# Relative logits of an attention row as four 64x64 tiles in two PSUM banks, with TensorE's other work dealt out over the slots in half products

## The chip, the cores and the metric

The kernel runs on one core of a Trainium2 chip. The metric is the time of one execution on the device in microseconds (us), as the median of several runs. One of the executions was recorded by the hardware profiler; all rows shown below come from that one.

## What is computed

The input is 8 images of 256 channels and 64x64 pixels, in float32. A halo attention comes first, then a recurrent network.

```
q  = wq @ ln_c(x);  k, v = wkv @ ln_c(x)        # 8 heads of 32 channels
# per block of 8x8 pixels: 64 queries against a window of 14x14 = 196 keys
attn = q * SCALE @ k.T + bias(q, height_rel, width_rel)
attn = softmax(mask(attn))
x  = x + w_out @ (attn @ v) + b_out
t  = tokens(x)
t  = t + recurrent(ln_t(t), U, V, b)            # gates i, c, o over 4096 steps
```

The bias is the part that the change concerns. For each query it is a dot product with one row of `height_rel` for the key's row in the window, and one with a row of `width_rel` for the key's column. These products are the relative logits.

## The kernel before

The attention is done in 64 rows; a row is a strip of 8 lines of pixels of one image, with 8 blocks and 8 heads. A row is worked in 8 units `u`; a unit is two blocks and four heads. On TensorE each unit is a slot with this order: `turn_next` (line 572: transposes of the probabilities of the unit two slots back), then some other work, then `scores` of this unit (562), then `weigh_next` (590: probabilities times values of the unit two slots back). All queues are in program order, written out by hand, and semaphores hold them together.

The chain of one unit runs over four engines. `scores` writes one pair of PSUM banks, which all units share. VectorE takes the row maximum (`largest`, 991), ScalarE the exponentials with their sums (`weigh`, 848), VectorE the reciprocal of the sums (`invert_sums`, 997), GpSimd multiplies (`divide_probs`, 1241), and two slots later TensorE transposes. The next unit's `scores` waits for the exponentials of this one, as the banks are shared; `turn_probs` waits for the product of GpSimd.

The other work of TensorE in row `n` belongs to other rows. `after` is the next row and `ahead` the one behind it, `far` the third; `before` and `past` are the last two rows and `late` the one ahead of them. `keys`, `values` and `queries` (492, 513) are the projections of `ahead`, into the banks MISC_A and MISC_B. `output` (492) is the projection of the row `before`. `mean1`, `var1`, `spread1` (441, 446, 453) normalise `far`, and `mean2`, `var2`, `spread2` normalise rows that are finished; both use the bank STAT_BANK. `relate` (538, 542) makes the relative logits of `after`.

`relate` runs twice a row, for even and for odd blocks, each time into MISC_A. Its stationary operand is 128 rows by 64 columns; as the weights of the four heads form a block diagonal, half of these rows are zeros. VectorE moves the result into the augmented queries with four `place_relative` operations (982) for each of the two. The next row's `scores` multiplies these with rows of ones in the keys, so that the bias comes out of the same product as the logits.

One queue, that of SyncE (SP), issues all transfers in order. For a row it issues the load of x, the store of the sum, the store of the keys, their load with the halo, the store of the values, 16 loads of the values with the halo, the load of the residual, and the store of the normalised row (which waits for `scale2`, line 970). `store_keys` and `store_values` wait for ScalarE's evictions (811, 816), and each load waits for the store ahead of it.

The recurrent stage begins when the attention has ended, at about 2737 us in the recorded execution, and lasts to the end.

Of the kernel before, what the change touches and what calls it, by code (L numbers as in the profile page):

```python
# [75 lines left out]
def metaformer(nc, x, wq, wk, wv, wo, b_out, rel_y, rel_x, U, V, bias, ident_d, mean_d, onehot_d, mask_d, out):  # L76
    ctx = ExitStack()
    with ctx:
# [38 lines left out]
        xn = carve(G, BAND)  # L117
# [4 lines left out]
        rely = carve(BLK, P)  # L122
        relx = carve(2, BLK, P)
        mask = carve(ROWS, NB)
        ident = carve(P)
        mean_w = carve(P)
        x_r = [carve(G, BAND) for _ in range(2)]
# [7 lines left out]
        xs = carve(BAND)  # L135
# [300 lines left out]
        def _(pe):  # L436
# [19 lines left out]
            def mean1(n):  # L456

                pe.wait_ge(xs1_ready, count(n, 1, 1))
                await_(pe, xn_ready, count(n, 1))
                await_(pe, tn_ready, count(n, 1, -5))  # L460
                mean_of(xs).then_inc(mean1_ready, 1)

            def mean2(n):
                pe.wait_ge(xs2_ready, count(n, 1, 1))
                await_(pe, xc1_ready, count(n, 1, 6), ROWS)
                await_(pe, tn_ready, count(n, 1))
                mean_of(xs).then_inc(mean2_ready, 1)
# [22 lines left out]
            def project(bank, w, m, rhs):  # L490
                for kt in range(G):
                    last = mm(ps[:, bank, :], w[:, kt, m * P:(m + 1) * P], rhs(kt), start=(kt == 0), stop=(kt == G - 1))  # L492
                return last

            def keys(n, m):

                if m == 0:
                    pe.wait_ge(xn_ready, count(n, 1, 1))
                    await_(pe, t_ready, count(n, 2, -6))
                else:  # L500
                    pe.wait_ge(k_evac, count(n, 2, 1))
                project(MISC_B, w_k, m, lambda kt: xn[:, kt, :]).then_inc(k_ready, 1)

            def values(n, i):

                if i == 0:
                    await_(pe, r_evac, count(n, HEADS, -(HEADS // 2)))
                else:
                    pe.wait_ge(k_evac, count(n, 2, 2))
                for s in range(2):  # L510
                    t = 2 * i + s
                    for kt in range(G):
                        last = mm(ps[:, (MISC_A, MISC_B)[i], C * s:C * s + C], xn[:, kt, P * t:P * t + P], w_v[:, kt, :],
                                  start=(s == 0 and kt == 0), stop=(s == 1 and kt == G - 1), skip_group_check=True)
                last.then_inc(v_ready, 1)

            def queries(n, m):
                pe.wait_ge(v_evac, count(n, 2, m + 1))
                if m == 0:
                    await_(pe, r_evac, count(n, HEADS))  # L520
                else:
                    await_(pe, t_ready, count(n, 2, -5))
                project((MISC_A, MISC_B)[m], w_q, m, lambda kt: xn[:, kt, :]).then_inc(q_ready, 1)

            def relate(n, odd, ahead=True):

                if odd == 0:
                    pe.wait_ge(q_evac, count(n, 2, 2))
                else:
                    pe.wait_ge(r_evac, count(n, HEADS, HEADS // 2))  # L530
                    if ahead:
                        await_(pe, v_evac, count(n, 2, 3), 2 * ROWS)
                qv = q_b[n[1] % 2].rearrange("p g (o r c x) -> p g o r c x", o=2, r=BLK, c=BLK)
                rv = ps[:, MISC_A, :].rearrange("p (g r c x) -> p g r c x", g=G, r=BLK, c=BLK)
                halves = (slice(0, P // 2), slice(P // 2, P))
                for y in range(BLK):
                    for cols in halves:
                        mm(rv[cols, :, y, :, :], rely[:, y, cols], qv[:, :, odd, y, :, :], start=(y == 0), stop=False,
                           skip_group_check=True)
                for c in range(BLK):  # L540
                    for cols in halves:
                        last = mm(rv[cols, :, :, c, :], relx[:, odd, c, cols], qv[:, :, odd, :, c, :], start=False,  # L542
# [53 lines left out]
            def output(n, m):  # L596

                if m == 0:
                    pe.wait_ge(o_evac, count(n, DUOS, DUOS))
                    await_(pe, v_evac, count(n, 2, 8), 2 * ROWS)  # L600
                else:
                    pe.wait_ge(t_ready, count(n, 2, 1))
                    await_(pe, q_evac, count(n, 2, 8), 2 * ROWS)
                project(MISC_B, w_o, m, lambda kt: o_b[n[1] % 2][:, kt, :].rearrange("p (x r c) -> p r x c", x=NB, r=BLK))\
# [14 lines left out]
            def first_part(n):  # L619

                before, past, late = row(n, -1), row(n, -2), row(n, -3)
                after, ahead, far = row(n, 1), row(n, 2), row(n, 3)
                turn_next(n, 0)
                if exists(late):
                    spread2(late)
                if exists(after):
                    relate(after, 0)
# [4 lines left out]
                if exists(far):  # L632
                    mean1(far)
                if exists(ahead):
                    keys(ahead, 0)
                scores(n, 1)
# [3 lines left out]
                if exists(ahead):  # L640
                    keys(ahead, 1)
                    values(ahead, 0)
# [3 lines left out]
                turn_next(n, 3)  # L646
                if exists(past):
                    mean2(past)
                if exists(ahead):
                    values(ahead, 1)  # L650
# [4 lines left out]
                if exists(after):  # L655
                    relate(after, 1)
# [3 lines left out]
                turn_next(n, 5)  # L660
                if exists(far):
# [3 lines left out]
                if exists(before):  # L665
                    output(before, 0)
# [3 lines left out]
                turn_next(n, 6)  # L670
                if exists(ahead):
                    queries(ahead, 0)
                    queries(ahead, 1)
            def last_part(n):
                before, far = row(n, -1), row(n, 3)
# [756 lines left out]
```

## Time and profile before

| what | value |
|---|---|
| median of 3 runs | 4363.6 us (4363.17 to 4368.56) |
| the recorded execution | 4365.64 us |
| its span, first to last instruction | 4363.9 us |
| TensorE busy | 4289.0 us, 98% of the span |
| VectorE, ScalarE, GpSimd busy | 55%, 61%, 41% |
| mean granted clock of TensorE | 0.993 of full speed |

The difference of 1.7 us between the recorded execution's time and its span lies outside of the instructions. The page is read from the span's start; a row of the attention is found by the 8 starts of line 562 in it.

### The profile page before, as it was taken

To read this page: it belongs to the slowest core of one execution; us is meant where nothing else is said; L and a number is where in the kernel's file an instruction comes from. 1 tells how busy PE (TensorE), PEld (TensorE's weight loads), DVE (VectorE), ACT (ScalarE), POOL (GpSimd) and SP (SyncE) were. 2 spreads that over 40 slices of the span, in tenths; PEclk is the share of its full clock that TensorE was granted. 3 is DMA by queue.
4 is the path that set the end of the run, shared out by engine and by line. 5 is a ranking of instruction groups with operands and counts; after the bars stand their busy time and mean duration, and the time that the engine had idled before them with its cause. 6 is when DMAs were issued, how large, how long until landed. Compare 5 with 4: busy or idle time off the path is not lost. (4 is left out here: it accounts for less than half of the span.)

```text
span 4363.9 us, 137536 instructions
## 1 busy us (share of the span) xinstructions
PE 4289.0 (98%) x52160; PEld 3383.7 (78%) x52160; DVE 2391.4 (55%) x4057; ACT 2666.2 (61%) x7799; POOL 1792.8 (41%) x1165
## 2 busy tenths in 40 slices
PE   7999999999999999999999998999999999999998
PEld 5667766777667667776676775899999999999997
DVE  4666666666666666666666665333333333333333
ACT  4777777777777777777777775344444444444443
POOL 3555555555555555555555554101222222222221
PEclk9999999999999999999999999999999999999999
DMA  5455555555555555555555554401022022022000
GB/s 162 125 140 133 144 138 136 140 135 139 142 133 145 131 143 142 134 140 142 132 146 134 139 132 135 137 0 77 0 115 115 0 115 115 0 115 87 28 38 39
DMA packets 737115, 485.24 MB, mean 111 GB/s; under 512 B 548842, under 2 KB 682730, under 8 KB 733036
## 3 DMA queue, kind: packets, MB, share of 16 engines
q1 hardware_dynamic: 736748, 479.46, 39.8%
q8 instruction: 339, 5.55, 0.5%
q14 instruction: 28, 0.23, 0.0%
HBM read 310.79 MB, written 168.57 MB: 110 GB/s over the span
## 5 line engine op out<-in xcount | busy, mean ns | idle before, releaser
L848 ACT ACTIVATE arena<-ps,arena 128x196 f32<-128x196 f32 x2048 | 840.0, 422 | 728.0 <-PE ps L572 541.6
L1241 POOL TENSOR_TENSOR arena<-arena 128x784 f32<-128x784 f32 x512 | 764.3, 1493 | 1213.4 <-DVE arena L997 1210.6
L916 ACT ACTIVATE arena<-ps,gate_bias 128x128 f32<-128x128 f32 x1824 | 569.2, 363 | 869.5 <-PE ps L761 869.5
L761 PEld LDWEIGHTS ps<-arena 128*128 128x128 f32 x7296 | 862.6, 192 | 17.7 <-DVE arena L1144 1.8
L761 PE MATMUL ps<-arena 128*128 128x128 f32 x7296 | 864.0, 275 | 1.9 <-DVE arena L1144 1.6
L752 PE MATMUL ps<-arena 128*128 128x256 f32 x3648 | 840.6, 381 | 4.0 <-issue 4.0
L752 PEld LDWEIGHTS ps<-arena 128*128 128x128 f32 x3648 | 673.3, 191 | 82.4 <-issue 4.3
L991 DVE TENSOR_REDUCE arena<-ps 128x4 f32<-128x784 f32 x512 | 499.1, 975 | 434.5 <-PE ps L562 429.4
L492 PE MATMUL ps<-arena 128*128 128x512 f32 x1536 | 726.3, 603 | 2.0 <-DVE arena L965 1.4
L838 ACT ACTIVATE arena<-arena 32x512 f32<-32x512 f32 x512 | 582.2, 1137 | 9.7
L1136 DVE TENSOR_TENSOR arena<-arena 128x256 f32<-128x256 f32 x304 | 129.4, 426 | 836.5 <-ACT arena L916 836.5
L572 PE MATMUL ps<-arena 128*98 128x128 f32 x4096 | 557.2, 279 | 4.6 <-POOL arena L1241 4.1
L1301 POOL TENSOR_TENSOR arena<-arena 128x1024 f32<-128x1024 f32 x64 | 189.8, 2966 | 874.6 <-DVE arena L1144 874.6
L562 PEld LDWEIGHTS ps<-arena 64*64 64x64 f32 x8192 | 264.2, 132 | 269.3 <-issue 247.7
L562 PE MATMUL ps<-arena 64*64 64x196 f32 x8192 | 458.8, 339 | 11.9 <-ACT arena L848 11.9
L492 PEld LDWEIGHTS ps<-arena 128*128 128x128 f32 x1536 | 275.0, 193 | 251.2 <-issue 248.9
L572 PEld LDWEIGHTS ps<-arena 128*98 128x98 f32 x4096 | 428.0, 128 | 53.5 <-POOL arena L1241 6.6
L848 ACT ACTIVATION_READ_ACCUMULATOR arena<-ps,arena 128x1 f32 x2048 | 416.2, 203 | 0.0
L1002 DVE COPY arena<-ps 98x512 f32<-98x512 f32 x512 | 352.9, 689 | 112.1 <-PE ps L572 108.2
L982 DVE TENSOR_TENSOR arena<-ps,arena 32x512 f32<-32x512 f32 x512 | 352.0, 687 | 60.4 <-PE ps L542 46.3
L590 PEld LDWEIGHTS ps<-arena 98*32 98x32 f32 x16384 | 253.2, 110 | 153.4 <-issue 147.2
L590 PE MATMUL ps<-arena 98*32 98x64 f32 x16384 | 336.0, 223 | 7.1 <-DMA arena<-v_scratch 4.3
(70 smaller groups left out, 4230.6 us busy)
## 6 DMA issues: line engine op xcount, KB each, us to landing
arena<-v_scratch SPq DMA_DIRECT2D x1024, 98.0 KB
arena<-in_x SPq DMA_DIRECT2D x128, 512.0 KB, 4.3
arena<-k_scratch SPq DMA_DIRECT2D x256, 225.5 KB
arena<-tn_scratch SPq DMA_DIRECT2D x9, 4096.0 KB, 21.4
k_scratch<-arena SPq DMA_DIRECT2D x64, 512.0 KB, 3.7
v_scratch<-arena SPq DMA_DIRECT2D x64, 512.0 KB, 5.0
t_scratch<-arena SPq DMA_DIRECT2D x256, 128.0 KB, 4.4
tn_scratch<-arena SPq DMA_DIRECT2D x256, 128.0 KB, 3.2
```

The lines of the kernel that those rows point to most:

```text
L492: last = mm(ps[:, bank, :], w[:, kt, m * P:(m + 1) * P], rhs(kt), start=(kt == 0), stop=(kt == G - 1))
L562: last = mm(ps[Q * par:Q * par + Q, S_BANK + hl, 256 * a:256 * a + KEYS], q_a[n[1] % 2][dims, pair, i, Q * hl:Q * hl + Q], keys_of(k_line[ ...
L572: last = nc.tensor.transpose(ps[0:KH, PT_BANK + kh, P * s:P * s + P], probs[u % BUFS][:, s, KH * kh:KH * kh + KH], ident)
L590: last = mm(ps[D * j:D * j + D, O_BANK, lo:lo + Q], v_t[n[1] % 2][0:KH, 2 * duo + par, kh, D * h:D * h + D], p_t[u % 2][0:KH, kh, slot, Q ...
L752: mm(dst[:, m], w_u[:, k, kt, P * m:P * m + P], src[:, kt], start=(m == 0 and kt == 0), stop=False, skip_group_check=True)
L761: last = mm(ps[:, 3 * (r // 2 % 2) + k, lo:lo + COLS], w_h[:, k, kt, P * m:P * m + P], prev[:, kt, :], start=False, stop=(m == G - 1 and k ...
L838: copy(dst.rearrange("p (x o) q -> p o x q", o=2), q_b[n[1] % 2][lo:lo + D, g, :].rearrange("p (o q x) -> p o x q", q=Q, o=2), ACT.Copy)\
L848: last = copy(probs[u % BUFS][:, s, :], ps[:, S_BANK + s // 2, 256 * (s % 2):256 * (s % 2) + KEYS], ACT.Exp, bias=nmx[u % BUFS][:, s:s + 1 ...
L916: last = nc.scalar.activation(gate[k][:, COLS * m:COLS * m + COLS], ps[:, 3 * (r // 2 % 2) + k, COLS * (G * (r % 2) + m):COLS * (G * (r % ...
L991: nc.vector.tensor_reduce(nmx[u % BUFS], s, AX_X, ALU.max, negate=True).then_inc(mx_ready, 1)
L1002: cp(p_t[u % 2][0:KH, 1].rearrange("p l q -> p (l q)"), ps[0:KH, PT_BANK + 1, :]).then_inc(pt1_evac, 1)
L1241: nc.gpsimd.tensor_tensor(probs[u % BUFS], probs[u % BUFS], rc[u % BUFS].unsqueeze(2).to_broadcast([P, HPG, KEYS]), ALU.mult)\
```

## The change

`relate` runs once a row, in slot 0. It uses only the blocks of the weights that are not zero: four tiles of 64 rows by 64 columns, for two pairs of heads and for even and odd blocks. The pair of heads chooses the bank, MISC_A or STAT_BANK; even or odd chooses the partitions. The weight tables shrink to half their columns. The number of instructions is the same, 64 a row.

As STAT_BANK is now used by `relate` too, `mean1` waits until all eight `place_relative` operations have read it. `xn`, the normalised input, gets two buffers.

The slots get this other work: 0 `relate`; 1 `keys` 0 and the first half of `keys` 1; 2 the second half, the first half of `values` 0, `mean1`; 3 a half of each of `values` 0 and 1, `mean2`; 4 the last half of `values` 1, `output` 0; 5 `output` 1, `var1`, `var2`; 6 `spread1`, `queries` 0; 7 `spread2`, `queries` 1. A half is one of the two accumulation steps of a projection, or one of its two token tiles.

VectorE, ScalarE and GpSimd follow: the eight `place_relative` operations stand in VectorE's steps 0 to 2, `scale2` in step 7 of the row instead of step 0 of the next, `residual` in 5 and 6, `centre1` and `centre2` one step later, and on GpSimd `sum2`, `square1` and `square2` one step later. At the end of the attention one `scale2` and one `residual` are gone from the closing code.

```
-            def relate(n, odd, ahead=True):
+            def relate(n):
...
-                for y in range(BLK):
-                    for cols in halves:
-                        mm(rv[cols, :, y, :, :], rely[:, y, cols], qv[:, :, odd, y, :, :], start=(y == 0), stop=False,
+                tiles = [(slice(Q * pair, Q * pair + Q), slice(Q * odd, Q * odd + Q), odd,
+                          ps[:, (MISC_A, STAT_BANK)[pair], :].rearrange("p (g r c x) -> p g r c x", g=G, r=BLK, c=BLK))
+                         for pair, odd in ((0, 0), (1, 1), (0, 1), (1, 0))]
+                for y in range(BLK):
+                    for dims, to, odd, rv in tiles:
+                        mm(rv[to, :, y, :, :], rely[dims, y, :], qv[dims, :, odd, y, :, :], start=(y == 0), stop=False,
...
             def mean1(n):
...
-                await_(pe, tn_ready, count(n, 1, -5))
+                await_(pe, r_evac, count(n, HEADS, -HEADS))
...
             def keys(n, m, kts=both):
+                        await_(pe, q_evac, count(n, 2))
+                        await_(pe, r_evac, count(n, HEADS, -(HEADS // 2)))
...
             # VectorE, step(n), ahead of keep_turned and invert_sums
+                    if u == 1 and exists(after):
+                        place_relative(after, range(1, 4))
+                    if u == 2:
+                        if exists(after):
+                            place_relative(after, range(5, 8))
+                        if exists(before):
+                            keep_result(before, 3)
...
             # VectorE, step(n), behind invert_sums, ahead of largest
-                    if u == 1 and exists(after):
-                        place_relative(after, 0, range(1, HPG))
+                    if u in (0, 1) and exists(after):
+                        place_relative(after, range(4 * u, 4 * u + 1))
```

TensorE, slots 0 and 1 of a row. In the row before, `spread2` (453) and the even `relate` (538, 542) stand ahead of the scores (562), then weigh (590), turn (572), and `mean1` (441) and `keys` 0 (492) ahead of the next scores.

```order
L453 MATMUL ps<-arena 128x128 x4
L538 MATMUL ps<-arena 64x2x32 x16
L542 MATMUL ps<-arena 64x16x4 x16
L562 MATMUL ps<-arena 64x196 x8
L590 MATMUL ps<-arena 32x64 x16
L572 MATMUL ps<-arena 98x128 x8
L441 MATMUL ps<-arena 128x512
L492 MATMUL ps<-arena 128x512 x2
```

The same place now (542 and 546 are `relate`, 566 scores, 594 weigh, 576 turn, 495 projections of whole contraction):

```order
L542 MATMUL ps<-arena 64x2x32 x32
L546 MATMUL ps<-arena 64x16x4 x32
L566 MATMUL ps<-arena 64x196 x8
L594 MATMUL ps<-arena 32x64 x16
L576 MATMUL ps<-arena 98x128 x8
L495 MATMUL ps<-arena 128x512 x3
```

The 32 instructions of the odd `relate` have joined the 32 of the even one, `spread2` and `mean1` are gone from here, and three of the four instructions of `keys` stand in slot 1.

VectorE, steps 0 to 2 of a row before, from the maximum of unit 0 (991) to the reciprocal of unit 1 (997); 982 is `place_relative`, 1002 `keep_turned`, 1007 `keep_result`, 943 `centre1`:

```order
L991 TENSOR_REDUCE arena<-ps 128x4
L982 TENSOR_TENSOR arena<-ps,arena 32x2x4x64
L1002 COPY arena<-ps 98x512
L997 RECIPROCAL arena<-arena 128x4
L982 TENSOR_TENSOR arena<-ps,arena 32x2x4x64 x3
L991 TENSOR_REDUCE arena<-ps 128x4
L1007 COPY arena<-ps 128x2x128
L1002 COPY arena<-ps 98x512
L997 RECIPROCAL arena<-arena 128x4
L943 TENSOR_TENSOR arena<-arena,ps 128x1024
```

The same place now (992 the maximum, 983 `place_relative`, 1003 `keep_turned`, 998 the reciprocal, 1008 `keep_result`):

```order
L992 TENSOR_REDUCE arena<-ps 128x4
L983 TENSOR_TENSOR arena<-ps,arena 32x2x4x64 x3
L1003 COPY arena<-ps 98x512
L998 RECIPROCAL arena<-arena 128x4
L983 TENSOR_TENSOR arena<-ps,arena 32x2x4x64
L992 TENSOR_REDUCE arena<-ps 128x4
L983 TENSOR_TENSOR arena<-ps,arena 32x2x4x64 x3
L1008 COPY arena<-ps 128x2x128
L1003 COPY arena<-ps 98x512
L998 RECIPROCAL arena<-arena 128x4
```

In each of the steps 1 and 2, three `place_relative` operations now stand ahead of the reciprocal; before it was one in step 1 and none in step 2.

## Rows read from the trace of the kernel before

**Rows 1.** Busy time of the engines in the stretch of 53 attention rows.

```profile
core 0: us, PE busy (x) PEld busy (x) DVE busy (x) ACT busy (x) POOL busy (x), PEclk, DMA share, GB/s
396.46:2599.32 2202.86, 2202.86 (x34137) 1540.33 (x34133) 1472.81 (x2333) 1589.33 (x4665) 1198.18 (x848) 1.00 0.56 139
```

**Rows 2.** Timeline of TensorE, row 1021.05 to 1062.58; start, duration, count of matmul passes.

```profile
1021.05 0.89 PE L562 MATMUL ps<-arena 64*64 64x196 f32 x16
1021.88 0.65 PE L590 MATMUL ps<-arena 98*32 98x64 f32 x32
1022.46 1.08 PE L572 MATMUL ps<-arena 128*98 128x128 f32 x8
1023.38 1.02 PE L441 MATMUL ps<-arena 128*128 128x512 f32 x2
...
1028.38 1.88 PE L492 MATMUL ps<-arena 128*128 128x512 f32 x4
1030.10 1.89 PE L513 MATMUL ps<-arena 128*128 128x256 f32 x8
1031.91 0.89 PE L562 MATMUL ps<-arena 64*64 64x196 f32 x16
...
1038.33 1.08 PE L572 MATMUL ps<-arena 128*98 128x128 f32 x8
1039.34 1.15 PE L538 MATMUL ps<-arena 128*64 128x64 f32 x32
1040.32 1.10 PE L542 MATMUL ps<-arena 128*64 128x64 f32 x32
1041.36 0.89 PE L562 MATMUL ps<-arena 64*64 64x196 f32 x16
...
1062.58 0.89 PE L562 MATMUL ps<-arena 64*64 64x196 f32 x16
```

**Rows 3.** Timeline of VectorE in the same row, around the operations of `place_relative`.

```profile
1024.92 0.18 DVE L997 RECIPROCAL arena<-arena 128x4 f32<-128x4 f32 x1 [0.50 <-ACT arena L848]
1025.13 2.13 DVE L982 TENSOR_TENSOR arena<-ps,arena 32x512 f32<-32x512 f32 x3
1027.29 0.97 DVE L991 TENSOR_REDUCE arena<-ps 128x4 f32<-128x784 f32 x1
1028.19 0.41 DVE L1007 COPY arena<-ps 128x256 f32<-128x256 f32 x1
1028.58 0.69 DVE L1002 COPY arena<-ps 98x512 f32<-98x512 f32 x1
...
1041.58 0.68 DVE L982 TENSOR_TENSOR arena<-ps,arena 32x512 f32<-32x512 f32 x1 [0.61 <-PE ps L542]
1042.32 0.97 DVE L991 TENSOR_REDUCE arena<-ps 128x4 f32<-128x784 f32 x1
1043.32 0.69 DVE L982 TENSOR_TENSOR arena<-ps,arena 32x512 f32<-32x512 f32 x1
```

**Rows 4.** Timelines of TensorE and VectorE in a late row with little other work.

```profile
2644.20 1.94 PE L572 MATMUL ps<-arena 128*98 128x128 f32 x8 [0.21 <-POOL arena L1241]
...
2642.39 0.18 DVE L997 RECIPROCAL arena<-arena 128x4 f32<-128x4 f32 x1 [0.36 <-ACT arena L848]
...
2651.76 0.69 DVE L1002 COPY arena<-ps 98x512 f32<-98x512 f32 x1 [1.50 <-PE ps L572]
2652.37 0.17 DVE L997 RECIPROCAL arena<-arena 128x4 f32<-128x4 f32 x1
```

**Rows 5.** Waits of SP's queue on engines, 53 rows: us, times, longest.

```profile
SPq L235 <- DVE arena L970: 113.1, 51, 4.4
SPq L235 <- ACT arena L811: 33.2, 37, 3.3
```

**Rows 6.** Waits of TensorE ahead of the first row's values.

```profile
PE ps L513 <- DVE arena L982: 2.9, 1, 2.9
```

More of the change, by code:

```diff
@@ L498, in keys @@
+            both = range(G)
+            def keys(n, m, kts=both):
+                if kts[0] == 0:
                     pe.wait_ge(xn_ready, count(n, 1, 1))
[L499 to L510, printed above, removed]
+                    if m == 0:
+                        await_(pe, q_evac, count(n, 2, -1))
+                    else:
+                        await_(pe, q_evac, count(n, 2))
+                        await_(pe, r_evac, count(n, HEADS, -(HEADS // 2)))
+                last = project(BANKS[m], w_k, m, lambda kt: xn[n[1] % 2][:, kt, :], kts)
+                if kts[-1] == G - 1:
+                    last.then_inc(k_ready, 1)
@@ L617, in weigh_next, with slots @@
                     weigh_values(row(n, -1), u + UNITS - 2)
-            def first_part(n):
-                before, past, late = row(n, -1), row(n, -2), row(n, -3)
-                after, ahead, far = row(n, 1), row(n, 2), row(n, 3)
+            def slots(n):
+                before, past, after, ahead, far = row(n, -1), row(n, -2), row(n, 1), row(n, 2), row(n, 3)
                 turn_next(n, 0)
-                if exists(late):
-                    spread2(late)
                 if exists(after):
-                    relate(after, 0)
+                    relate(after)
                 scores(n, 0)
@@ L631, in first_part @@
                 turn_next(n, 1)
-                if exists(far):
-                    mean1(far)
                 if exists(ahead):
                     keys(ahead, 0)
+                    keys(ahead, 1, range(0, 1))
                 scores(n, 1)
@@ L640, in first_part @@
                 if exists(ahead):
-                    keys(ahead, 1)
-                    values(ahead, 0)
+                    keys(ahead, 1, range(1, 2))
+                    values(ahead, 0, range(0, 1))
+                if exists(far):
+                    mean1(far)
                 scores(n, 2)
@@ L654, in first_part @@
                 turn_next(n, 4)
-                if exists(after):
-                    relate(after, 1)
+                if exists(ahead):
+                    values(ahead, 1, range(1, 2))
+                if exists(before):
+                    output(before, 0)
                 scores(n, 4)
@@ L679, in last_part @@
                 turn_next(n, 7)
-                if exists(far):
-                    spread1(far)
-                if exists(before):
-                    output(before, 1)
+                if exists(past):
+                    spread2(past)
+                if exists(ahead):
+                    queries(ahead, 1)
                 scores(n, 7)
@@ L1057, in step @@
                             floor2(past)
-                        if exists(after):
-                            place_relative(after, 1, range(2, HPG))
-                    if u == 7 and exists(far):
+                    if u == 6 and exists(far):
                         scale1(far)
+                    if u == 7 and exists(past):
+                        scale2(past)
                     largest(n, u)
@@ L1086, in _ @@
             all_rows(dve, step)
-            end, past, late = (0, ROWS - 1), (0, ROWS - 2), (0, ROWS - 3)
-            residual(past, 1)
+            end, past = (0, ROWS - 1), (0, ROWS - 2)
             keep_result(end, 2)
@@ L1091, in _ @@
             invert_sums(end, UNITS - 1)
-            scale2(late)
             centre2(past)
@@ L1096, in _ @@
             residual(end, 0)
-            residual(end, 1, MISC_A)
+            residual(end, 1)
             sums = x_r[end[1] % 2]
```

172 lines of the change are left out of this document (78 added, 94 removed).

## Prediction

> **What bounds the kernel now.** I read the busy time by stretch first, then the timelines of TensorE and VectorE over one row, then the waits. In the 53 rows from 396.46 to 2599.32 TensorE is busy for all of the 2202.86 us, 41.56 us a row, at full granted clock [rows 1]; the view of waits lists none for it there. The other engines are busy for half to three quarters of that stretch. So a row costs what TensorE's instructions in it cost, until another chain becomes longer. The row that I work with runs from one first score at 1021.05 to the next at 1062.58, 41.53 us [rows 2]. The recurrent stage behind the attention is not touched, so every microsecond comes out of the 64 rows and their two ends.
>
> Each instruction of TensorE here shows as two passes (8 scores, 16 passes). One `relate` is 64 passes [rows 2].
>
> **What the change takes from TensorE.** The odd `relate` lasts from 1039.34 to the next score at 1041.36, 2.02 us. The turn ahead of it takes 1.01 us (1038.33 to 1039.34) where a turn ahead of a 128x128 product takes 0.92 (1022.46 to 1023.38), so its removal is worth 2.02 + 0.09 = 2.11 us a row [rows 2]. All other work of TensorE stays in the row; it is cut into halves and moved, and a half still has the full array and the full columns.
>
> The `relate` that stays has 128 passes instead of 64, in four tiles instead of two. The trace has no tile of this kind, so I bound it. Below: the scores run on 64x64 tiles too, 16 passes of 196 columns in 0.83 us (1021.05 to 1021.88), 3780 columns a us; at this rate the 128 x 64 = 8192 columns take 2.17 us, and the weigh products, 32 passes of 64 columns in 0.58 us (1021.88 to 1022.46), give 2.32 us for 128. The old `relate` moves 64 x 64 columns in 2.02 us, 2030 a us; the scores are 1.9 times as fast, so four tiles do go together there [rows 2]. Were the new one in the steps of the old, 32 steps with four tiles each instead of two, it takes 2.02 us again; each of these rates has a fixed start in it that the longer series pays once. I take 2.02, with 1.8 to 2.35 for the range. Above: if only two tiles go together, it is 128 passes at the old 31.5 ns, 4.04 us.
>
> Row by TensorE alone: 41.53 - 2.11 = 39.42 us.
>
> **What the change makes late.** VectorE's list is what I worked through, from the first score S0 of a row. It takes one `place_relative` ahead of the first maximum, as now in the odd case: done in time, the maximum starts 0.96 us after the score (1042.32 against 1041.36), so this one is free [rows 2, 3]. Then three follow where one stood. The first starts 1.00 us after the maximum started (1042.32 to 1043.32), each is 0.72 us (three and the next start: 1025.13 to 1027.29), so `keep_turned` starts at S0 + 0.96 + 1.00 + 2.15 = 4.11, and the reciprocal 0.61 later (2651.76 to 2652.37), at 4.72 us [rows 3, 4]. Today it starts at 3.87 (1024.92 against 1021.05) [rows 2, 3]. From reciprocal to the turn that waits for it, over GpSimd, are 1.81 us (2642.39 to 2644.20), so unit 0 can be turned at S0 + 6.53 [rows 4].
>
> TensorE gets there at this time: scores and weigh 1.41 (1021.05 to 1022.46), turn 0.92, `keys` 0 1.72 (1028.38 to 1030.10), which is 4.05. The first half of `keys` 1 writes MISC_A, which the third job has read at 0.96 + 1.00 + 1.43 + 0.69 = 4.08, plus a signal of 0.07 (an estimate): 0.10 us of wait. A half is 0.86, and a product ahead of scores is 0.09 longer than 1.72 (1030.10 to 1031.91 is 1.81); S1 = S0 + 5.10, and the turn of slot 2 comes at 6.51 [rows 2]. So slot 2 waits next to nothing.
>
> Slot 3 does. The second maximum starts at S1 + 0.96, three more jobs and the start take 1.00 + 2.15, then comes `keep_result`, 0.39 (1028.19 to 1028.58), and `keep_turned`, 0.61 [rows 3, 4]: the reciprocal of unit 1 starts at 5.10 + 5.11 = S0 + 10.21, and its turn can start at 12.02. TensorE alone would be there at 6.41 + 5.00 = 11.41 (a slot with two and a half products or a mean: 1.41 + 0.92 + 2.58 + 0.09 = 5.00). That is **0.61 us a row lost**, all in slots 1 to 3, with the wait of `mean1` for the eighth job (S1 + 4.15 against 4.1) inside it. Behind slot 3 nothing is late: `centre1` and `centre2` stand ahead of a reciprocal, but by the same reckoning the turns behind them still have 0.3 us and more in hand.
>
> Row: 39.42 + 0.61 = 40.03, **1.50 us saved a row**. A faster `relate` is worth its full difference, as S0 is where VectorE's list begins.
>
> **What covers the rest.** The moves of `spread2`, `residual`, `scale2` and the squares cost nothing as long as a semaphore is there before TensorE asks. `queries` 1 now stands in slot 7, and its eviction must end ahead of `relate`; worked through ScalarE's list as I did VectorE's, I estimate that it ends 0.6 us ahead. If that cover is gone, each 0.1 us late is 6 us in all. SP's queue is moved past as well: values are evicted one slot later, so their 16 loads end later, but a row's values are asked for in slot 2 of the next row, by my estimate some 7 us behind. SP itself waits for engines 113.1 + 33.2 us in 53 rows, 2.76 us a row [rows 5], so its own round is 41.56 - 2.76 = 38.8 us. That is less than 40.03, but only by 1.2.
>
> **The sum.** 58 rows have all neighbours: 58 x 1.50 = 87 us. Ahead of the first row TensorE waits 2.9 us for `place_relative` [rows 6], and one `relate` less stands there; I take 3 us. For the three first and the three last rows, where chains and loads bind as much as TensorE, and for the shorter close I estimate 5 us together (0 to 10). 95 us off the profiled execution's 4365.6 (span 4363.9, and 1.7 outside of it) is 4270.6; that execution lay 2.0 us above the median of the runs, so I predict 4268 us, 2.2% faster.
>
> **The rivals.**
> - No new wait. If the reciprocal's lateness hides, as TensorE's slots come longer than worked out, a row is 39.42: 58 x 2.11 + 8 = 130 us off, 4233. For it: only 0.61 us of slack is missing. Against it: the list of VectorE is in program order, and nothing else in steps 1 and 2 can give way.
> - The queue of transfers becomes the bound. Its round is 38.8 us on average, and it waits in chain for each store to land. If the new order costs it 2 us (a later sync, a fuller row), rows fall to about 40.8: 58 x 0.73 + 8 = 50 us off, 4313. For it: only 1.2 us of slack. Against it: the bytes are the same, and 7 us of lead take up single slow rounds. It decides from 40.0 us a round.
> - The tiles go only two at a time, and the change does not do what it says. The new `relate` is 4.04 us, the row 40.03 + 2.02 = 42.05 with VectorE's wait unchanged: 58 x 0.52 = 30 us more, less 8: 4386, **slower**. It turns into a loss from a `relate` of 3.5 us on. Against it are the scores' rate [rows 2].
>
> A rule of the Trainium skill speaks for this last rival. "TensorE: Matmul & The Clock Gate", Part 3 (packing small matmuls), says that a weight load overlaps running matmuls only when the row group differs. Each of the four tiles shares its row group with the tile that runs, so by it loads and matmuls would take turns. Here the old `relate`, whose two tiles both use all rows, contradicts it: 64 passes, each with its own load, are done in 2.02 us [rows 2], and one after the other would not fit in this.
>
> **How the numbers follow.** About 0.2% (9 us) is what a measurement of this kernel tells from no change. Chances: the forecast, rows of 39.7 to 40.4, 4245 to 4295: 0.52. No new wait, 4225 to 4245: 0.14. Transfers bind, 4295 to 4330: 0.16. Two at a time, 4386: 0.08. The rest, 0.10, is a wait that I have not found: 0.06 of it still faster, 0.03 the same, 0.01 slower. Faster 0.88, same 0.03, slower 0.09. The range 4225 to 4320 holds the first two cases and most of the third, some 0.8; the forecast's own range is 4245 to 4295, with the bounds of `relate` (58 x -0.2 to +0.33) in it.
>
> **What would show it.** In the profile after: rows of about 40.0 us; a `relate` of 2.0 us from turn to score, with twice the passes; TensorE idle about 0.1 us ahead of slot 1's third `keys` instruction, and some 0.5 us ahead of the turn in slot 3, released by GpSimd, and no wait in slots 4 to 7; reciprocals of units 0 and 1 some 4.7 and 5.1 us behind their scores; SP still with waits on engines. Wrong would be: `relate` near 4 us; a wait for the values' loads at the weigh products in slot 2; an idle VectorE while slot 3's turn waits; or a long wait at `relate` for the eviction of the queries.

## The result and the profile after

The changed kernel takes 4346.9 us (median of 6 runs, 4341.6 to 4353.7) against 4363.9 for the kernel before on the same chip: ratio 0.9959, 95% interval 0.9947 to 0.997. That is 0.4% faster, 17 us; predicted were 2.2% and 4268 us, and the range ended at 4320. The profiled execution took 4343.1 us (span 4341.3), where the sum had 4270.6: 72.5 us are missing.

The stretch of 53 rows that answers to [rows 1] reads, in the same columns:

```profile
395.74:2583.42 2187.68, 2145.53 (x34132) 1442.83 (x34133) 1452.22 (x2333) 1580.13 (x4665) 1199.89 (x848) 1.00 0.56 140
```

A row is 41.28 us on average instead of 41.56. TensorE's busy time fell by 57 us, but 42 us of idle time have appeared where there was none. A row without disturbance, from one first score to the next, is 40.71 us, and answers to [rows 2] so (start, duration, passes, idle time ahead):

```profile
1013.87 0.90 PE L566 MATMUL ps<-arena 64*64 64x196 f32 x16 [0.22 <-issue]
1014.69 0.65 PE L594 MATMUL ps<-arena 98*32 98x64 f32 x32
1015.28 1.08 PE L576 MATMUL ps<-arena 128*98 128x128 f32 x8
1016.19 3.01 PE L495 MATMUL ps<-arena 128*128 128x512 f32 x6
1019.13 0.89 PE L566 MATMUL ps<-arena 64*64 64x196 f32 x16
...
1024.40 0.89 PE L566 MATMUL ps<-arena 64*64 64x196 f32 x16
1025.23 0.65 PE L594 MATMUL ps<-arena 98*32 98x64 f32 x32
1026.12 1.08 PE L576 MATMUL ps<-arena 128*98 128x128 f32 x8 [0.24 <-POOL arena L1233]
...
1041.95 1.08 PE L576 MATMUL ps<-arena 128*98 128x128 f32 x8
1043.09 0.62 PE L453 MATMUL ps<-arena 128*128 128x128 f32 x4
...
1052.36 1.16 PE L542 MATMUL ps<-arena 64*64 64x64 f32 x64
1053.34 1.11 PE L546 MATMUL ps<-arena 64*64 64x64 f32 x64
1054.58 0.89 PE L566 MATMUL ps<-arena 64*64 64x196 f32 x16
```

The 128 passes of `relate` (L542, L546) run four tiles together, but the score comes 2.22 us after their start, with 0.22 of "issue" ahead of it: time in which TensorE waited for nothing that the profile shows. Two waits hide in modelled durations: six passes of `keys` (L495) are given 3.01 us where four take 1.88, and the turn at 1041.95 is followed by `spread1` 1.14 us later, where a turn otherwise takes 0.92. Starts show what durations don't.

VectorE over the same three slots, as in [rows 3]:

```profile
1013.85 0.68 DVE L983 TENSOR_TENSOR arena<-ps,arena 32x512 f32<-32x512 f32 x1 [0.67 <-PE ps L546]
1014.82 0.97 DVE L992 TENSOR_REDUCE arena<-ps 128x4 f32<-128x784 f32 x1 [0.29 <-PE ps L566]
1015.82 2.13 DVE L983 TENSOR_TENSOR arena<-ps,arena 32x512 f32<-32x512 f32 x3
1017.99 0.69 DVE L1003 COPY arena<-ps 98x512 f32<-98x512 f32 x1
1018.71 0.18 DVE L998 RECIPROCAL arena<-arena 128x4 f32<-128x4 f32 x1
...
1020.09 0.97 DVE L992 TENSOR_REDUCE arena<-ps 128x4 f32<-128x784 f32 x1 [0.49 <-PE ps L566]
...
1024.32 0.18 DVE L998 RECIPROCAL arena<-arena 128x4 f32<-128x4 f32 x1
```

The reciprocals of units 0 and 1 start 4.84 and 5.19 us behind their scores (1018.71 - 1013.87, 1024.32 - 1019.13); predicted were 4.7 and 5.1.

And the view of waits, empty for TensorE before, now has (us, times, longest):

```profile
PE ps L576 <- POOL arena L1233: 12.5, 53, 0.2
PE ps L546 <- issue: 8.3, 12, 1.2
PE ps L594 <- issue: 5.7, 10, 1.1
PE ps L566 <- issue: 4.1, 18, 0.4
```

The first is slot 3's turn, in every row. The others come in some rows only, inside dense series, as here at the end of `relate`:

```profile
1340.69 1.11 PE L546 MATMUL ps<-arena 64*64 64x64 f32 x63
1342.73 0.21 PE L546 MATMUL ps<-arena 64*64 64x64 f32 x1 [0.93 <-issue]
1343.31 0.89 PE L566 MATMUL ps<-arena 64*64 64x196 f32 x16 [0.37 <-issue]
```

I call these stalls. In rows 5 to 57 (counted from 0) they lengthen slot 0 (S0 to S1) by 0.18 us a row on average and slot 7 (S7 to the next S0) by 0.25; rows 2 and 3 lose 5.6 and 2.2 us in slot 0 beside that (in row 2 a stall of 2.8 us, in which the granted clock falls to half, for 6.8 us). Below, "excess" is this mean over the step's undisturbed length (its 20th percentile over these rows).

```profile
q8 instruction: 339, 5.55, 0.5%
```

5.55 MB in 339 packets is 16.4 KB each, which is 64 bytes for each of 256 instructions. The packets are TensorE's: 275 of them start in rows 5 to 57, and TensorE's 70384 records there are 274.9 times 256. A row has 1328 instructions, 5 x 256 + 48, so the boundary moves through the row by 48 a row and returns about every 5.3 rows. Nearly all stalls stand where a boundary falls between the last fifth of `relate` and the end of slot 0's weigh. There the boundary before, 256 instructions back, is 2 to 3.3 us away (without the stall); further on in the row it is 5.5 to 10.6 us away. Not every close pair stalls: with boundaries in slot 7's weigh and in the middle of `relate`, 2.9 us apart, there is none. What a stall waits for is taken up again in the part on the prediction.

### The profile page after: what moved, and what is told of

Same layout as the page of the kernel before. It is cut to its first block, busy times and chain, and to the rows that moved or that the text cites. A ratio compares the mean times of both kernels' runs of the same rounds, so it can differ in the third digit from the quotient of the medians.

```text
span 4341.3 us, 137341 instructions
## 1 busy us (share of the span) xinstructions
PE 4209.2 (97%) x52160; PEld 3257.2 (75%) x52160; DVE 2367.8 (55%) x4057; ACT 2656.0 (61%) x7799; POOL 1794.8 (41%) x1165
## 3 DMA queue, kind: packets, MB, share of 16 engines
q8 instruction: 339, 5.55, 0.5%
## 4 chain that ended last, share of the span: by engine, by line
PE 43%; issue 30%; POOL 24%; DVE 1%; POOLq 1%; ACT 0%; DMA 0%; SPq 0%; DVEq 0%; ACTq 0%
PE ps L764 19%; PE ps L755 18%; POOL arena L1233 11%; POOL arena L1216 2%; POOL arena L1207 2%; PE ps L495 2%; POOL arena L1219 2%; POOL arena L1201 2%; POOL arena L1210 2%; POOL arena L1194 2%; POOL arena L1229 1%; PE ps L576 1%; PE ps L566 1%; PE ps L521 1%; PE ps L594 1%
## 5 line engine op out<-in xcount | busy, mean ns | idle before, releaser
L495 PE MATMUL ps<-arena 128*128 128x512 f32 x1536 | 742.3, 601 | 5.8 <-DVE arena L983 2.7
L495 PEld LDWEIGHTS ps<-arena 128*128 128x128 f32 x1536 | 266.6, 193 | 215.6 <-issue 211.5
```

## The experiments

Each ratio is to the kernel before on the same chip; its median was 4362.7 to 4367.5 us on the five chips used, so times of different groups can differ by 0.1% for that alone.

**Three edits, one by one and together.** VectorE's eight `place_relative` operations are called jobs or additions below, numbered 0 to 7. The first edit moves waits of TensorE ahead of `relate`.

```diff
 turn_next(n, 0)
+wait_alone(pe, k_loaded[n[1] % 2], par_count(n, 16 * HPG))
+wait_alone(pe, qa_ready, count(n, HEADS, HEADS))
+wait_alone(pe, r_evac, count(n, HEADS, HEADS))
 relate(after)
```

(and out of `scores`.) 

> The changed kernel with one edit: the three waits that stand by themselves ahead of the first score of a row (keys loaded, queries in place, positions added) are moved ahead of relate; the wait for the exponentials stays. Theory A: in the changed kernel TensorE is idle for about 0.2 us between the last pass of relate and the first score, because the four waits take its sequencer about 0.15 us each and relate's instructions go by so fast that it has no lead left to hide them. Then the time from the start of relate to the score falls from 2.22 to about 2.05 us and the undisturbed row from 40.71 to between 40.50 and 40.65 (VectorE's first addition starts no earlier, so part may come back in slots 1 to 3): 4 to 12 us off 4347. Rival: the 0.2 us are the drain of relate's tiles, which the score has to wait for; then nothing changes, 2.22 us and 40.71 us stay.

Measured: 4347.0 us (ratio to before 0.9957, 0.9943 to 0.9971), no change. But the gap was what the theory says:

```profile
1227.38 1.16 PE L542 MATMUL ps<-arena 64*64 64x64 f32 x64
1228.36 1.11 PE L546 MATMUL ps<-arena 64*64 64x64 f32 x64
1229.29 0.85 PE L562 MATMUL ps<-arena 64*64 64x196 f32 x16
...
1233.68 1.10 PE L495 MATMUL ps<-arena 128*128 128x512 f32 x2 [0.16 <-DVE arena L982]
```

From `relate` to score it is now 1.91 us, and slot 7 falls from 4.65 to 4.34. Two thirds come back at once: VectorE's jobs start when `relate` ends, so `keys` 1 now waits longer for job 3, and slot 0 grows from 5.27 to 5.48. The rest went into more stalls (27 gaps instead of 20). The rival, a drain of the tiles, is out.

```diff
-place_relative(after, range(5, 8))                        # u == 2
+place_relative(after, range(6, 8))
-place_relative(after, range(4 * u, 4 * u + 1))            # u in (0, 1)
+place_relative(after, (range(0, 1), range(4, 6))[u])
```

> The changed kernel with one edit in VectorE's order: the sixth of the eight additions (job 5) stands behind the reciprocal of unit 0, beside job 4, instead of ahead of the reciprocal of unit 1. Theory: slots 1 to 3 of the changed kernel lose about 0.85 us a row in three waits on VectorE (keys 1 for job 3, mean1 for job 7, the turn of slot 3 for the reciprocal), and VectorE is idle for some 0.45 us ahead of the second maximum. With job 5 in that gap the steps S1 to S2 and S2 to S3 fall from 5.28 and 5.31 to 5.00 to 5.10 us, the row from 40.71 to about 40.2, 25 to 30 us off 4347. Rival: the second maximum is put off by the job, its exponentials and reciprocal with it, and the turn of slot 3 waits as long as before: row 40.7, no change of more than 5 us. S0 to S1 stays 5.27 by both.

Measured: 4322.4 us (0.9904, 0.9887 to 0.992), 24.5 us less than the changed kernel. S1 to S2 is 5.00 and S2 to S3 5.12, the undisturbed row 40.25. Nearly as the theory said.

```diff
-await_(pe, rstd2_ready, count(n, 1, -4))
+await_(pe, floored2, count(n, 1, -4))
```

> The changed kernel with one edit: spread1 waits until VectorE has read the variances (floored2) instead of until GpSimd has inverted the second of them (rstd2_ready). Theory: spread1, which the change moved from slot 7 to slot 6, now comes before GpSimd is through with the second inversion, and S5 to S6 holds 0.24 us of that wait; then S5 to S6 falls from 4.82 to 4.58 us, the row from 40.71 to 40.47, about 14 us off 4347. Rival: the 0.24 us are given back in slot 7 or 0 by what depends on it (scale1, the eviction of the queries ahead of relate): row 40.7, no change.

Measured: 4330.8 us (0.9925, 0.9908 to 0.9941), 16 us less. `spread1` starts 0.91 us after its turn, S5 to S6 is 4.57, the row 40.46:

```profile
1037.05 1.08 PE L576 MATMUL ps<-arena 128*98 128x128 f32 x8
1037.96 0.60 PE L453 MATMUL ps<-arena 128*128 128x128 f32 x4
```

> The three edits together (waits ahead of relate, job 5 behind the reciprocal of unit 0, spread1 waits for the reading only). Theory: the waits are independent places of TensorE's program, so the savings add up: undisturbed row 39.7 to 39.9 us, which is what the prediction's TensorE sum of 39.42 gives with only the wait of keys 1 for job 3 (0.27) and a rest left. The irregular stalls of slots 0 and 7 (0.44 us a row on average) are not touched, so the whole is about 45 to 58 us off 4347, 4290 to 4302. Rival: one long chain (VectorE's list or SP's queue) is right behind and binds at about 40.3: then 20 to 25 us off, about 4323.

Measured: 4303.3 us (0.9855, 0.9838 to 0.9871), 1 us above the forecast's range. The undisturbed row is 39.8, as expected; the average of rows 5 to 57 is 40.70, since the excess of slots 0 and 7 grew to 0.62. So the waits add up, and the stalls are a matter of their own.

**Is it the boundary?** A product of 0.86 us between `relate` and the scores, with one more job ahead of the first maximum:

```diff
 relate(after)
+keys(ahead, 0, range(0, 1))
 scores(n, 0)
...
-keys(ahead, 0)
+keys(ahead, 0, range(1, 2))
...
-place_relative(after, range(1, 4))                        # u == 1
+place_relative(after, range(2, 4))
-place_relative(after, range(4 * u, 4 * u + 1))
+place_relative(after, (range(0, 2), range(4, 5))[u])
```

> The changed kernel with the first product of keys 0 (0.86 us of TensorE) moved from slot 1 to slot 0, between relate and the scores, and with the second addition (job 1) moved ahead of the first maximum, which then costs VectorE nothing. The irregular stalls of slots 0 and 7 (0.44 us a row on average, up to 1.4 us in one row) all stand at the same place, counted in TensorE's instructions, modulo 256, which is the size of one instruction packet, and only where the packet boundary before is less than about 3.3 us back. Theory: it is the second boundary that comes too soon; with 0.86 us of sparse work in the dense stretch its distance grows by as much, and the average excess of slots 0 and 7 falls from 0.43 to 0.15 us or less, while the undisturbed row stays within 0.15 of 40.71: 10 to 25 us off 4347. Rival: the stalls come from traffic at that time of the row (the values' loads); then their sum stays at 0.43.

Measured: 4335.1 us (0.9938, 0.9919 to 0.9956). Slot 0's excess fell from 0.18 to 0.05, slot 7's stayed (0.26), the row is 40.85. Half a hit: the product stands behind `relate`, and does nothing for boundaries inside it, which I had not thought of.

The same on top of the three edits, and then with all of `keys` 0 there and jobs 0 to 2 ahead of the first maximum:

```diff
 relate(after)
-keys(ahead, 0, range(0, 1))
+keys(ahead, 0)
 scores(n, 0)
```

> The kernel with the three edits (waits ahead of relate, job 5 behind the reciprocal of unit 0, spread1 waits for the reading only), and the first product of keys 0 between relate and the scores with job 1 ahead of the first maximum. Theory: undisturbed row 39.6 to 39.9 (39.76 for the three alone), irregular excess of slots 0 and 7 down from 0.62 to 0.2 us: 4262 to 4282, against 4303. Rival (traffic): the excess stays at 0.6 and the time at 4300.

> As the kernel before, with both products of keys 0 (1.72 us) between relate and the scores and jobs 1 and 2 ahead of the first maximum. Theory: two boundaries are now at least 3.7 us apart, so no stall is left in slots 0 and 7 (excess below 0.05); the undisturbed row is 39.6 to 40.0, as keys 1 now waits up to 0.4 us for job 3: 4255 to 4275. Rival: VectorE's list is too long for the shorter slot 1 and the turn of slot 2 waits 0.5 us more: 4290.

Measured: 4314.0 (0.9874, 0.9852 to 0.9896) and 4336.0 us (0.9928, 0.9911 to 0.9945), both misses. Slot 0's excess is 0.07 and 0.00, slot 7's 0.38 in both, for the same reason; and a product between `relate` and scores costs 0.3 us more than in its old place (slot 7 is 5.50 and 6.36 where 4.34 and the products make 5.20 and 6.06). My claim that boundaries would be 3.7 us apart was wrong for those inside `relate`.

```diff
+for _ in range(48):
+    pe.sem_inc(passed, 1)
 pe.wait_ge(norm_consts, 16 * 2)
```

> The changed kernel with 48 instructions that only raise a semaphore ahead of TensorE's first wait, before the first row; no row differs. A row has 1328 instructions of TensorE, 5 x 256 + 48, so the boundaries of the 256-instruction packets move through the row by 48 from one row to the next. Theory: the 48 ahead move every stall one row earlier: those of slot 0 from rows 13, 14, 19, 20, 24, 25, 29, 34, 35, 36, 40, 41, 45 to rows 12, 13, 18, 19, 23, 24, 28, 33, 34, 35, 39, 40, 44, those of slot 7 from rows 14, 20, 25, 30, 36, 41, 46, 52 to 13, 19, 24, 29, 35, 40, 45, 51 (counted from 0; some near the limit may come or go). Rival: they belong to the transfers or to the other engines' loops and stay in their rows, or come anywhere. The time stays at 4340 to 4355 by both.

Measured: 4336.1 us (one run), 4 us under the range that both sides gave. The rows with more than 0.5 us of excess in slot 7, which show it cleanest:

```
changed kernel  9 14 20 25 30 36 41 46 47 52 53 57
48 ahead        5 8 11 13 19 24 25 29 35 40 45 51 56
```

Ten of the thirteen (8, 13, 19, 24, 29, 35, 40, 45, 51 and 56) are rows of the first line less one, as forecast; of the pairs 46, 47 and 52, 53 one row each is left, and 5, 11 and 25 are new. In slot 0 the list moves in the same way (13, 14, 19, 20, 24, 25 to 12, 13, 18, 19, 23, 24). No transfer and no other engine was touched. The stalls belong to the count of TensorE's instructions.

**Without stalls, and with.** Four kernels: fewer waits, smaller additions, and a row of exactly 5 x 256 instructions with the boundaries at two places.

```diff
-await_(pe, (pt0_evac, pt1_evac)[kh], count(n, UNITS, u))   # turn_probs
-await_alone(pe, p_ready, count(n, UNITS, u))               # scores
+await_(pe, p_ready, count(n, UNITS, u))
```

(and likewise `pt1_evac` at the second half of `weigh_values`, `k_loaded` and `qa_ready` no longer alone, `r_evac` ahead of `relate` and `xn_ready` of `keys` 1 dropped.)

> The kernel with the three edits, with 23 of TensorE's 40 semaphore instructions a row taken out: waits that an earlier wait of TensorE already covers are dropped, and waits that stood alone are put on the matmul behind them. No matmul moves. A row has 1305 instructions of TensorE instead of 1328, so boundaries move through the row by 25 a row instead of 48. Theory: stalls now come in runs of six or seven neighbouring rows with three or four free rows between, at the same index modulo 256; their average per row stays (0.5 to 0.7 us) and so does the time, 4295 to 4310. Rival: the semaphore instructions themselves, at 0.15 us each on the sequencer, are what is missing in the dense stretch; then the stalls fall by half or more and the time to 4285.

Measured: 4284.6 us (0.9807, 0.9791 to 0.9824). Stalls come in runs, as the theory says (slot 0: rows 6, 7, 15 to 18, 25 to 28, 35 to 39, 45, 47, 48 and 56), but fewer: the excess of slots 0 and 7 is 0.47 instead of 0.62, and rows 2 to 4 lose 6 us instead of 11. The time is the rival's, but its reason is borne out in part only: the stalls fell by a quarter, where it had half or more. The undisturbed row is the same 39.8. It is the fastest kernel with all of the computation, 1.9% under the kernel before.

```diff
-tt(to_all[to:to + D, :, a, odd::2, Q * hl:Q * hl + Q],
+tt(to_all[to:to + D, 0:1, a, odd::2, Q * hl:Q * hl + Q],
```

> The changed kernel with each of VectorE's eight additions cut to one half of its columns (the second half of the positions of each head is left out of the sum). Theory: the 0.27 to 0.31 us that S0 to S1, S1 to S2 and S2 to S3 each have over 5.00 are waits for VectorE's list; with eight additions of about 0.37 us instead of 0.69 all three fall to 5.00 to 5.05 and the undisturbed row to about 39.87 (40.71 less 0.84): 45 us off 4347. What is left over the 39.42 of the prediction's TensorE sum is then the wait of spread1 (0.24) and the gap ahead of the score (0.2). Rival: a slot with two and a half products simply costs TensorE 5.27; then the row stays at 40.7.

Measured: 4297.1 us (0.9848, 0.9828 to 0.9867). Slots 0, 1 and 2 are 5.00, 5.00 and 5.01, the undisturbed row 39.86. So VectorE's eight jobs cost 0.85 us a row.

```diff
+if (kh, par, j) == (1, 0, 3) and 1 <= u <= 6:
+    continue                                               # weigh_values
+for _ in range(32):                                        # 160 in the other
+    pe.sem_inc(passed, 1)
```

> As the kernel with 23 waits out, with one more covered wait dropped and six of the 128 weigh products a row left out (one in each of slots 1 to 6; the weighted sum lacks them), which makes a row 1280 = 5 x 256 instructions of TensorE, so that the boundaries stand at the same place in every row. 32 instructions that only raise a semaphore, ahead of the first row, put them at positions 165, 421, 677, 933 and 1189 behind the first score, where no stall was seen. Theory: no row between 5 and 58 has a stall in slots 0 and 7, every row is the undisturbed one (39.4 to 39.7 us, 0.2 less than with the products), and the time is 4245 to 4265. Rival: what stalls TensorE is not the place of the boundaries; then the average excess of 0.5 to 0.6 us stays and the time is 4285 to 4295.

> The same program as the kernel before, with 160 instead of 32 of the instructions ahead of the rows (60 of them at the start, 100 ahead of the first relate), which puts the boundaries at positions 37, 293, 549, 805 and 1061, where stalls were seen. Theory: every row stalls once in slot 0, by 0.6 to 1.3 us; the time is 40 to 70 us above that of the kernel before, though every row has the same instructions in the same order. Rival: no difference between the two beyond 10 us (the later start may cost up to some us).

Measured: 4253.2 (0.9737, 0.9721 to 0.9754) and 4277.2 us (0.9787, 0.977 to 0.9803). The waits of TensorE in rows 5 to 57, first with the boundaries in free places:

```profile
PE ps L495 <- DVE arena L984: 11.3, 53, 0.3
PE ps L545 <- issue: 0.3, 1, 0.3
```

and with the boundaries in slot 0's weigh:

```profile
PE ps L591 <- issue: 13.1, 25, 1.3
PE ps L495 <- DVE arena L986: 0.9, 4, 0.3
```

One row of the second kernel:

```profile
1440.14 0.85 PE L561 MATMUL ps<-arena 64*64 64x196 f32 x16
1440.92 0.30 PE L591 MATMUL ps<-arena 98*32 98x64 f32 x2
1442.47 0.64 PE L591 MATMUL ps<-arena 98*32 98x64 f32 x28 [1.25 <-issue]
```

The same rows in the same order stall or don't stall, by how many instructions went ahead of the first. The size was off: of the 24 us between the two, 13.5 are there by row 5 (13.2 of them ahead of the first score, where the added instructions stand), 11 in the rows. Of these 11, slot 0 makes 7; four more drops of the clock (in six rows against two, 1.43 us each) make 6, which the theory did not have; slot 2 gives 2 back. So the stalls were not the whole difference. The 39 gaps last 25 us in all, but more than half disappears in the wait of `keys` 1 for job 3, which is shorter where a stall came first (11.3 against 0.9 us above). Both undisturbed rows are 39.8, not 39.4 to 39.7: the left-out products were worth 0.03 us, not 0.2.

**Moving the boundaries on purpose.**

```diff
+pe.wait_ge(norm_consts, 32)     # pairs, between the products of every third
+pe.wait_ge(proj_consts, 48)     # (fourth) row; long satisfied
```

> The changed kernel, all of its work in its order, with semaphore instructions that hold nothing up (two waits each that are long satisfied) put between the products of every third row, 112 to 131 of them in slots 1 to 7 of that row, where a product covers them. They move the packet boundaries past the part of the row where stalls were seen: in rows 1 to 63 they stand at positions 117 to 230 behind the first score, modulo 256. Theory: the average excess of slots 0 and 7 falls from 0.43 to below 0.05 us, and the two long stalls of rows 2 and 3 (5.6 and 2.2 us) go too; the undisturbed row stays 40.71; 4347 less 23 and 8 is 4316 (4310 to 4325). Rival: the added instructions hold up the sequencer more than they save; then the rows that have them are longer by 1 us and more, and the time is 4335 or above.

> The kernel with the three edits and 23 waits out (4285 us), with 156 such instructions in every fourth row, so that boundaries stand at positions 121 to 205 in every row but the last. All of the computation is in it. Theory: no stalls in slots 0 and 7 (0.47 us a row before) nor in row 4 (6 us); with an undisturbed row of 39.75 that is about 4285 less 25 and 6, 4250 to 4262. Rival: 156 instructions are too many to be covered in one row; then those rows are longer by 2 us or more and the time is 4270 or above.

Measured: 4361.7 (1.0001, 0.999 to 1.0012) and 4324.9 us (0.9916, 0.9899 to 0.9933). The rival holds. In the second, 2 gaps are left, but each fourth row is about 4 us longer (slot 0 6.8 instead of 5.4, slots 3 to 5 some 0.8 each), more than the stalls were worth. In the first, 36 gaps at the same index: with the added instructions around, positions near 230 are no longer free.

```diff
+turn_next(n, 0, (0,))
+relate(after, (0,))
+turn_next(n, 0, (1,))
+relate(after, (1,))
-turn_next(n, 0)
-relate(after)
```

> The kernel with the three edits and 23 waits out (4285 us), with the second half of slot 0's turn (four transposes, 0.46 us) put into the middle of relate, between its 32 row products and its 32 column products. The number and order of all other instructions stay, so the boundaries fall where they fell. Theory: a stall is what is missing to about 3 to 4 us between two boundaries, so with 0.46 us more in the dense stretch it shrinks by as much: the average excess of slots 0 and 7 falls from 0.47 to 0.15 to 0.3 us, fewer rows stall, and the time is 4265 to 4280 if the undisturbed row (39.72) grows by no more than 0.1. Rival: a boundary inside dense work stalls by its own fixed length, whatever the distance; then excess and time stay (0.47 us, 4285), or grow by the two more changes of tile shape (0.1 us each, 4295).

Measured: 4301.2 us (0.9845, 0.9829 to 0.9861). Gaps fall from 21 to 11 and the excess of slots 0 and 7 from 0.47 to 0.28; most positions between 31 and 93 behind the first score, where the kernel without the split stalls by 0.1 to 1.2 us, are free. So the distance of the boundaries matters, as the theory had it. But slot 7 grew from 4.34 to 4.63, the undisturbed row to 40.13, and the clock fell in more rows: slower by 17 us in all.

## Why the prediction was wrong, step by step

**TensorE's own work: right.** Four tiles go together, and without the gap a `relate` takes 1.91 us (2.02 taken). The row of the halved additions, 39.86, less `spread1`'s wait (0.24) and the gap (0.31), is 39.31 for TensorE alone; predicted 39.42. The rival of two tiles at a time, at 4.04 us, is out. The prediction leaned it on a rule of the Trainium skill, "TensorE: Matmul & The Clock Gate", Part 3, that a load overlaps running matmuls only where the row group differs. It applied the rule wrongly: in the order of the diff each tile uses the other half of the rows than the tile just ahead of it, so the rule does not make the tiles take turns, and the 1.91 us neither bear it out nor contradict it.

**VectorE's lateness: mechanism right, size off.** 0.85 us a row instead of 0.61. The wait of `keys` 1 was 0.27, not 0.10, and `mean1` cost 0.27, where it had been counted inside slot 3's wait.

**"No wait in slots 4 to 7": wrong.** In the prediction's account of what covers the rest, the moves of `spread2`, `residual`, `scale2` and the squares were costed, the one of `spread1` was not. It came a slot earlier with its old wait for GpSimd's second inversion: 0.24 us a row, 14 predicted and 16 us measured when it goes.

**The step that failed: "Row: 39.42 + 0.61 = 40.03".** It takes TensorE's time as a sum over passes, as though its instructions were always there when the array is free. That held in the old row. The new one came to 40.71 us undisturbed and 41.28 on average. In it the same 64 matmuls of `relate` go by in one stretch of 2 us instead of two, and two costs come out that had been covered: semaphore instructions that stand alone (0.31 us a row), and stalls at packet boundaries.

The account, on the profiled executions: undisturbed row 40.71 instead of 40.03 (VectorE 0.24 more, `spread1` 0.24, the gap 0.31, TensorE itself 0.11 less), 58 x 0.68 = 39 us. Stalls 53 x 0.43 = 23 and, with the clock behind the first of them, 8 in rows 2 and 3: 31 us. Four drops of the clock in the 53 rows against one, 1.43 us each: 4 us; no run shows what makes it drop. Together 74; missing were 72.5 (what differs lies in the first and the last rows). With waits and stalls removed, and six products left out, 4253 us are measured, below the 4268 predicted.

**The transfers** do not bind. SP's queue still waits for engines, 87.8 us in 53 rows, 1.66 a row, against 2.76 in [rows 5]:

```profile
SPq L235 <- ACT arena L819: 82.8, 49, 4.4
SPq L235 <- ACT arena L814: 5.0, 4, 2.7
```

**What a stall waits for.** The trace dates the 16 KB packets too. In the stalls of rows 19, 20, 24, 29 and 30 no packet was under way, but one had just landed. Taken in order, one packet for each boundary, no boundary of rows 5 to 57 is crossed sooner than 1.16 us after the landing of its packet, in any of the 17 recorded kernels (4655 boundaries). The crossings with an idle gap of more than 0.25 us, some 300, all come 1.2 to 1.7 us after it. In the changed kernel the packet of such a crossing starts 0.1 to 1.8 us after the boundary before was crossed and takes 0.9 to 1.6 us, so the crossing follows the boundary before by 3.0 to 4.3 us. The stall of row 2 ends at 147.07, 1.4 us after its packet landed at 145.65. The free close pairs fit: they are crossed 1.2 to 1.9 us after the landing, just in time. So a stall ends 1.2 to 1.7 us after the landing of the next 256 instructions, and its length is what is missing to that. This rests on the dates in the traces; no run moved a landing by itself. Shown by experiments is that stalls stand at the boundaries and become fewer with more time between them.

What stays open is what fills the time between landing and crossing, why packets start sooner or later after a crossing, and why fewer semaphore instructions made fewer stalls.

## What to carry to other kernels

Making small matmuls faster also makes their instructions come faster: where 256 of them go by in some 3 us, look for "issue" ahead of the array, number the instructions, see whether the gaps share an index modulo 256, and compare their ends with the landings of the instruction packets. Take waits that an earlier wait covers out first (here worth some 19 us), and put sparse work into the dense stretch only if its new place costs less than the stalls. When an operation moves to an earlier slot, go through each of its old waits.

## What the runs showed of the hardware

A boundary between blocks of 256 instructions stalls TensorE by up to 1.4 us in the regular rows of the changed kernel (2.8 in row 2) when dense instructions follow dense ones. It stalls it by nothing in those rows of the kernel before, where boundaries are crossed no less than 4.5 us apart. In rows 5 to 57 of all traces no boundary is crossed sooner than 1.16 us after its packet landed. The Trainium skill, "Runtime: NRT & Kernel Launch" (Instruction fetch mechanics), says that instructions come in blocks of 16 KiB, or 256, and that crossing one is mostly hidden. The traces agree with the size (16.4 KB a packet, gaps at one index modulo 256), and with the hiding in the kernel before; in the changed kernel it costs 0.43 us a row.

A semaphore instruction that stands alone takes 0.15 us of TensorE's sequencer: the 48 of them at the start of the run with 48 ahead are 0.151 us apart. Behind a dense `relate`, four of them are 0.3 us that no product covers.

In 4 of the 53 rows the granted clock fell to half, 1.2 GHz, for 3.4 us, in slot 5 to 6, behind the sixteen one-column passes of `var1` and `var2` and the scores that follow; the step is then 6.25 us instead of 4.82. In the other 49 rows the same work is followed by no drop. The kernel before had one such row. A stretch with a drop, in the columns of [rows 1]; the granted clock, third from the end, is 0.61 and 0.50:

```profile
753.00:756.00 3.00, 3.00 (x48) 2.84 (x45) 2.45 (x4) 1.74 (x9) 2.79 (x3) 0.61 0.31 97
756.40:757.00 0.60, 0.60 (x2) 0.08 (x2) 0.56 (x1) 0.58 (x2) 0.60 (x1) 0.50 0.37 131
```
